# Moving two attention-output loads within the sync engine's list

### What does this kernel compute?

```python
x = x + 0.5 * ffn(layernorm(x))
q, k, v = (layernorm(x) @ w.T for w in (w_q, w_k, w_v))
g = sigmoid(gate)
x = x + (g * retrieve(q, memories, memory_norms)
         + (1 - g) * local_causal_attention(q, k, v)) @ w_o.T
x = x + 0.5 * ffn(layernorm(x))          # ffn: (silu(x @ wg.T) * (x @ wu.T)) @ wd.T
```

### Which lines change?

Chunk 0's load moves up by two steps in the list of the last batch's third turn: from behind the store of the turn's first half and the second set of row maxima to ahead of both. Chunk 1's load, with its wait for the buffer, moves from behind the very last store of the core to behind the store of the last turn's first half. No transfer is added or dropped.

```diff
@@ -855,6 +855,8 @@
                         load(*after_groups(b, g, 3))
                     if not (last and g == GROUPS - 1):
                         max_rows(sp, *after_groups(b, g, 1), 0)
+                    if last and g == 2:
+                        load_o(0, 0)
                     if b and g == 0:
                         load_sums(b - 1)
                     elif b and g == 1:
@@ -862,8 +864,9 @@
                     store_o(G, 0)
                     if not (last and g == GROUPS - 1):
                         max_rows(sp, *after_groups(b, g, 1), 1)
-                    if last and g == 2:
-                        load_o(0, 0)
+                    else:
+                        sp.wait_ge(ffn2.ol.sem, ffn2.ol.after(DK - 1))
+                        load_o(0, 1)
 
             sp.wait_ge(am_done.sem, am_done.after(2 * B * BT - 1))
             load(0, 2)
@@ -872,8 +875,6 @@
             for b in range(B):
                 core_turn(b, b == B - 1)
             store_o(B * GROUPS - 1, 1)
-            sp.wait_ge(ffn2.ol.sem, ffn2.ol.after(DK - 1))
-            load_o(0, 1)
             load_sums(B - 1)
```

### What does the profiler show before the change?

One profiled execution on the slowest core, in us unless ns is written; L12 is line 12 of the kernel. 1 busy time (PEld: TensorE's weight loads), 2 busy tenths in 40 slices (PEclk: granted clock), 3 DMA queues, 4 the chain that ended last, 5 costly groups with the idle time before them and its releaser, 6 DMA issues. The chain is left out here.

```text
span 1307.0 us, 21622 instructions
## 1 busy us (share of the span) xinstructions
PE 1240.7 (95%) x8055; PEld 870.7 (67%) x8104; DVE 800.6 (61%) x1528; ACT 603.4 (46%) x938; POOL 382.7 (29%) x557
## 2 busy tenths in 40 slices
PE   6999999999999978999999999999958899999998
PEld 5888888888888755444444444444424788889997
DVE  6564664655654459788888888888821444344441
ACT  5364442625344220576766667676635233322232
POOL 3252433414242320222222222222212233222223
PEclk9999999999999989899999999999979899999999
DMA  8020210202021553856665555663011211111200
GB/s 291 1 65 34 65 52 30 68 14 82 5 77 37 106 120 57 115 92 99 99 98 109 83 85 94 100 96 62 18 41 39 46 51 39 41 40 45 49 17 17
DMA packets 85872, 87.41 MB, mean 67 GB/s; under 512 B 16380, under 2 KB 68604, under 8 KB 85500
## 3 DMA queue, kind: packets, MB, share of 16 engines
q1 hardware_dynamic: 85576, 86.01, 31.1%
q10 hardware_dynamic: 192, 0.02, 0.0%
HBM read 51.75 MB, written 33.84 MB: 65 GB/s over the span
## 5 line engine op out<-in xcount | busy, mean ns | idle before, releaser
L1394 DVE TENSOR_REDUCE part_mx<-bank 128x1 f32<-128x512 f32 (+2 forms) x576 | 364.2, 685 | 62.7 <-PE bank L1671 60.4
L1154 ACT ACTIVATE PT<-big 128x1024 f32<-128x1024 f32 (+3 forms) x384 | 298.2, 810 | 191.8 <-PE big L1690 191.0
L1671 PE MATMUL bank<-K,Q 96*128 96x128 bf16 (+2 forms) x1280 | 201.0, 266 | 8.8 <-DVE part_mx L1394 3.7
L560 ACT ACTIVATE silu<-big 128x512 f32<-128x512 f32 x128 | 76.5, 597 | 283.9 <-PE big L502 266.7
L1690 PE MATMUL big<-Q,K 99*128 99x512 bf16 (+3 forms) x768 | 189.1, 330 | 16.0 <-ACT PT L1154 14.3
L974 POOL TENSOR_SCALAR_AFFINE_SELECT PT<-PT 128x256 f32<-128x256 f32 x256 | 103.1, 406 | 326.1 <-ACT PT L1154 322.6
L1671 PEld LDWEIGHTS bank<-K,Q 96*128 96x128 bf16 x1280 | 102.2, 98 | 114.3 <-DVE part_mx L1394 56.6
L1705 PE MATMUL bank<-PT,Vg 128*32 128x512 f32 (+3 forms) x1536 | 164.9, 501 | 1.7 <-ACT PT L1154 1.3
L524 PE MATMUL bank<-wd_h,gT_h 128*128 128x256 f32 x512 | 148.5, 290 | 7.0 <-POOL gT_l L647 6.9
L647 POOL TENSOR_TENSOR gT_l<-silu,gT_h 128x512 fp32r<-128x512 f32 x64 | 84.6, 1323 | 206.4 <-ACT gT_h L566 206.3
L524 PE MATMUL bank<-wd_l,gT_h 128*128 128x256 f32 x512 | 144.9, 283 | 0.0
(11 more groups left out here) (207 smaller groups left out, 1985.7 us busy)
## 6 DMA issues: line engine op xcount, KB each, us to landing
Q<-q_parts SPq DMA_DIRECT2D x192, 64.0 KB, 5.0
K<-k_parts SPq DMA_DIRECT2D x96, 128.0 KB, 5.4
v_groups<-va SPq DMA_DIRECT2D x32, 256.0 KB, 2.4
Vg<-v_groups SPq DMA_DIRECT2D x16, 512.0 KB, 8.0
o_groups<-Osb SPq DMA_DIRECT2D x32, 256.0 KB, 2.4
X<-in_x SPq DMA_DIRECT2D x8, 512.0 KB, 9.4
o_in<-o_groups SPq DMA_DIRECT2D x128, 32.0 KB, 1.8
o_in<-o_sums SPq DMA_DIRECT2D x128, 32.0 KB, 1.8
```

The source lines that it names most:

```text
L560: act.activation(silu[:, j % 2, :], half(j % 2), ACT.Silu).then_inc(f.silu_done.sem, 1)
L1154: act.activation(PT[:, h0:h0 + 2, 0:w], st[:, :, 0:w], ACT.Exp, scale=SCALE).then_inc(p_done.sem, 1)
L1394: dve.tensor_reduce(part_mx[:, g % 2, col:col + (nh - 1) * CT + 1:CT, slot], s, AX.X, ALU.max).then_inc(ring_free.sem, 1)
L1671: last = pe.matmul(s[:, j * nk * P:(j + 1) * nk * P], Q[g][0:PARTS, qt // CT, h0 + j, qt % CT * P:(qt % CT + 1) * P], K[g][0:PARTS, h0 + j ...
```

### How fast was the old version?

| what | value |
|---|---|
| median of three runs | 1309.38 us (1307.39 to 1309.51) |
| the profiled execution's own time | 1308.73 us |
| its span | 1307.0 us |
| TensorE busy | 1240.7 us (95%) |
| VectorE, ScalarE, GpSimd busy | 800.6, 603.4, 382.7 us |
| TensorE busy, 950 to 960 us | 8.22 of 10 us |
| TensorE busy, 960 to 972 us | 1.17 of 12 us |
| TensorE busy, 1012 to 1022 us | 5.70 of 10 us |

### What happened to the run time?

The edit saved 1.6% of the run time.

The kernel after the change takes 1288.35 us (median of four, 1287.81 to 1288.94), beside 1309.26 us for the kernel before: 20.9 us less, ratio 0.9843 with a 95% interval of 0.9826 to 0.986. The profiled execution took 1288.55 us, with a span of 1286.8 us. TensorE's share rises from 95% to 96%.

A forecast was written before the change was run, and what follows sets the result against it. The prediction took TensorE, busy for 95% of the span, as the bound; savings of 10.7 + 4.3 + 2.2 + 2 = 19.2 us gave 1290.2 us, with a range of 1287 to 1295.5 us.

The forecast's parts named there:

- The first hole closes: Last batch's last turn: chunk 0's load lands near 956 us, before ScalarE needs it near 959, removing TensorE's 10.7 us wait.
- The second hole closes: Second FFN: chunk 1's load becomes wholly hidden, removing TensorE's 4.3 us wait for VectorE's product behind the division.
- the lead: At the core's end: chunk 1's load would start some 25 us before the core ends.
- The lower clock behind each hole: Stretches after TensorE's two waits: full clock returns, saving 2.2 us (of 3.1) after the first, about 2 after the second.
- What is pushed back costs nothing: Third turn's first-half store and second row maxima slip about 5 to 16 us; TensorE needs the maxima later, so no charge.
- The way to the other side: Chunk 0's 32 issues at 1.4 us each end at 983, holding row maxima and division about 15 us longer: near 1320 us.

### Why was the prediction right, and where it was off?

The main cause of the measured 20.9 us: two loads of the attention output, each of 32 issues that together take the sync engine 16 us, stood too late in its list. TensorE waited 10.7 us for the first (the first hole) and 4.3 us for the second (the second hole), and then worked for some microseconds at the lower clock. In the traces before and after, the stretch with the first hole is 10.61 us shorter, the projection's stretch behind it 2.59 us, and the stretch with the second hole 7.15 us. Moving chunk 0's load alone gave 13.3 us, moving chunk 1's alone 7.9 us, and keeping TensorE busy in both holes with products that nobody reads, with the loads as late as before, 5.0 us.

**The first hole closes.** Foreseen: the issues begin at 938 us, end near 954 and land near 956, ahead of ScalarE near 959, which gives 10.7 us. The trace after shows 937.80, 954.14, VectorE's division at 955.57 and ScalarE's first read of its result at 958.80; the stretch with the hole is 10.61 us shorter. ScalarE does not wait for the division any more, so exponentials and scores go on.

**The second hole closes.** Foreseen: 4.3 us. With chunk 1's load moved alone, the first 96 products of the second FFN took 22.23 us instead of 29.37 with no wait among them. The step that failed here is the lead: "some 25 us before the core ends". The load began at 968.72, 18.8 us ahead of the last store, since it stands behind the store of the last turn's first half, which has to wait for that half. In the trace before, that store stands at 981.69, also only 19 us ahead of the last one at 1000.9, so the 25 us stand in neither trace. The load was still issued by 984.79, so no time hung on the error.

**The lower clock behind each hole.** This is the term that was mis-sized. The prediction counted 2.2 us behind the first hole, less than the 3.1 us that the granted clock of 0.76 gives, and 2 us as an estimate behind the second. Measured were 2.59 us in the projection's stretch and 7.15 - 4.30 = 2.85 us in the second FFN's, 5.4 us instead of 4.2. That is 1.2 of the 1.85 us between the forecast 1290.2 and the measured 1288.35; the rest is smaller than the scatter of the kernel before. These sizes are those of one execution each. With chunk 1's load moved alone, the projection's stretch behind a first hole of 11.0 us took 5.87 us, only 1.3 us more than without a hole; with chunk 0's load moved alone, the second hole of 4.80 us was followed by 2.5 us of lost clock. So the mechanism is right, and the size behind the first hole differs by 1.3 us from one execution to another.

That the clock follows TensorE's own idleness was taken for granted in the prediction; it is shown by the run in which useless products filled both holes: with the loads as late as before, the projection took 3.0 us instead of 5.2, and the products behind the second hole started 0.23 us apart instead of 0.43. The Trainium skill, in the section "What's actually happening" of "TensorE: Matmul & The Clock Gate", says that the throttled 1.2 GHz is the default and that activity releases the 2.4 GHz; the trace agrees, with products of 512 columns starting 0.43 us apart behind a hole and 0.23 us apart once the clock is full. The same page, in "Wait — 56ns, not 53.3ns?", gives 426.7 and 215.7 ns for the two levels; the first agrees with the 0.43 us here, while 96 of these products take 21.99 us at the full clock, 0.229 us each, and the measurement decides.

**What is pushed back costs nothing.** Foreseen: the store and the second row maxima have slack. The last row maxima were issued at 955.85 to 956.44 instead of 950.72 to 951.31, with 1.8 us to landing, and TensorE first wants them at 965.14. No wait appeared there: between the fifth block and the second FFN the last turn takes 22.41 us before and after.

**The way to the other side** was that issues in a busy turn take 1.4 us each. Nearly all took 0.42 us, as before; of chunk 0's load only one took over 1 us, the last with 1.82 us.

### What carries over to other kernels?

A load that is many small issues has a length of its own in the queue's list, here 16 us, and must be placed by when its last issue lands, against the time when the first in-order engine reaches its consumer. The "Rules for kernel authors" in "DMA: Bandwidth & Descriptors" of the Trainium skill say to issue early and wait late. The runs agree: the two loads began 13.55 and 32.56 us earlier, and the kernel took 20.9 us less. What stands behind the load in the same list has to be checked, as it is pushed back: here a store by 16.0 us and three transfers of row maxima by 5.0 to 5.2 us, and no wait followed.

The two holes on TensorE cost more than their length: the slow products behind them took 2.6 and 2.85 us more in the profile before, with holes of 10.7 and 4.3 us.

### What did the runs show of the hardware that was not expected?

Products whose results nobody reads made the kernel faster: 59 of them in the two holes took 5.0 us off the time with both loads as late as before, and the products behind the second hole started 0.23 us apart instead of 0.43.

The last turn has a place where TensorE waits 1.5 us and then 1.6 us for the normalisation of the second FFN's input. In the profiles of the kernel before, the one after and the one with chunk 0's load moved alone, the granted clock stays at 1.00 behind it. In the profile with chunk 1's load moved alone it falls and eight products of 512 columns take 1.94 us instead of 1.06, as they do in the profile with useless products in both holes; this cost 3.1 and 1.6 us. TensorE's timeline with chunk 1's load moved alone, then that of the kernel before, at the same work:

```profile
990.93 1.03 PE L1691 MATMUL big<-Q,K 99*128 99x256 bf16 x4 [1.58 <-DVE xT_l L494]
...
991.89 1.94 PE L1706 MATMUL bank<-PT,Vg 128*32 128x512 f32 x8
```

```profile
990.96 0.61 PE L1690 MATMUL big<-Q,K 99*128 99x256 bf16 x4 [1.58 <-DVE xT_l L494]
...
991.50 1.06 PE L1705 MATMUL bank<-PT,Vg 128*32 128x512 f32 x8
```

The waits are the same in all five, so the two waits alone don't decide it, and what does was not tried. It may be a part of why the times of these two kernels scatter by 4 to 6 us and those of the kernel after by 1.1, which is not shown: the kernel before scatters by 6.7 us over its 16 executions, although its profile has the clock of 1.00 there. There are other such places: from 500 to 550 us, ahead of every edit, the granted clock is 0.93 in the profile with useless products and 0.86 in the four others, which goes with its reaching the last turn 2.55 us earlier.
